# Reordering all engines of a cross-attention and mixture-of-experts kernel, with the products of zeros, the clearing of buffers and two loads placed anew

### Which function is being tuned?

```python
q = (layernorm(x) @ W_q)   # 16 heads, each of two halves q1, q2 of 8
k = (ctx @ W_k)            # likewise k1, k2
v = (ctx @ W_v)            # 16 heads of 8
s1 = q1 @ k1.T * SCALE + mask
s2 = q2 @ k2.T * SCALE + mask
attn = softmax(s1) - lam * softmax(s2)          # lam: one number for each head
out = rms_normalised(attn @ v) * rms_scale * 0.2
x = x + out @ W_o
t = layernorm(x)
gates = sigmoid(t @ expert_sel.T)               # 32 experts, the top 4 kept
h = relu(t @ keys[e]) * gate[e]                 # 64 wide for each expert
x = x + sum over e of h[e] @ values[e]
```

### Which lines change?

Five things are changed. GpSimd no longer clears `qm`; VectorE does it as its second to fourth instruction. The first mask tile arrives in two halves, the first ahead of the second x chunk. The transfer of `keys` (and all behind it in its queue) waits until the DMA into `qm[1]` has landed. The products of zeros are three times 1,536 columns at the start instead of three times 1,024, then single groups of 512 columns (`warm(n)`, `warm_end()`) in place of one of 1,024 and one of 1,536 and of two of 1,024 before the experts; four of the new ones stand among the attention steps and one behind them. The lists of TensorE, ScalarE and VectorE are written out in a new order.

```diff
@@ -45,8 +45,7 @@
 PIECE = 512
 KP = KW // PIECE
 
-START_WARM = (1024, 1024, 1536)
-WAIT_WARM = (1024, 1024)
+START_WARM = 1536
 ACT_HEADS = 2
 
 PAIRS = NU // 2
...
@@ -224,8 +223,9 @@
         def _(sp):
             sp.dma_start(x_all[:, tiles(0), :], x[:, tiles(0), :]).then_inc(x_in[0], 16)
             sp.dma_start(kqv_sb[:, 0:2 * P], kqv[:, 0:2 * P]).then_inc(wk_in, 16)
+            sp.dma_start(mask_sb[:, 0, 0:HP // 2, :], mask[:, 0, 0:HP // 2, :]).then_inc(mask_first, 16)
             sp.dma_start(x_all[:, tiles(1), :], x[:, tiles(1), :]).then_inc(x_in[1], 16)
-            sp.dma_start(mask_sb[:, 0, :, :], mask[:, 0, :, :]).then_inc(mask_in[0], 16)
+            sp.dma_start(mask_sb[:, 0, HP // 2:HP, :], mask[:, 0, HP // 2:HP, :]).then_inc(mask_in[0], 16)
             sp.dma_start(ctx_sb[1][:, :], ctx_last).then_inc(ctx_in[1], 16)
             sp.dma_start(mask_sb[:, 1, :, :], mask[:, 1, :, :]).then_inc(mask_in[1], 16)
             sp.dma_start(lam_in[:, :], lam_rows.to_broadcast([P, 4 * H * DH])).then_inc(lam_in_s, 16)
@@ -241,6 +241,7 @@
                     sp.dma_start(qm[i][j::NG, :, j, :], q_parts[i][j::NG, :, :]).then_inc(qm_in[i], 16)
 
             head_rows(1)
+            sp.wait_ge(qm_in[1], 16 * NG)
             sp.dma_start(ew[:, 0:KW], keys).then_inc(keys_in, 16)
             sp.dma_start(mask_sb[:, 3, :, :], mask[:, 3, :, :]).then_inc(mask_in[3], 16)
             sp.dma_start(spread[:, :], spread_in).then_inc(spread_in_s, 16)
@@ -264,10 +265,6 @@
                     r = slice(64 * b, 64 * b + 64)
                     ones = v_sb[c][r, :, :, :, b, DH:VB].rearrange("p t n j v -> p (t n j) v")
                     nc.gpsimd.memset(ones, 1.0).then_inc(v_init, 1)
-
-            pool.wait_ge(v_init, 3 * NC)
-            for i in range(1, NT):
-                nc.gpsimd.memset(qm[i][:, :, :, :], 0.0).then_inc(qm_clear, 1)
 
             def weights_low(w):
                 cols = slice(w * PIECE, (w + 1) * PIECE)
@@ -347,6 +344,8 @@
 
             def project_k(c, h):
                 pe.wait_ge(ctx_t_ok, c + 1)
+                if c == 0:
+                    pe.wait_ge(wk_in, 16)
                 if c:
...
@@ -429,6 +432,23 @@
                                        start=(g % 2 == 0 and o == 0), stop=True, skip_group_check=True)
                 mm.then_inc(pv_done, 1)
 
+            def open_banks():
+                pe.wait_ge(zeros_ok, 1)
+                for r in range(SR):
+                    keep_warm(START_WARM, sc_ps[r])
+                pe.matmul(sc_ps[SR - 1][:, 0:P], zeros[:, :], zeros[:, :], start=False, stop=True,
+                          skip_group_check=True).then_inc(seedable, 1)
+
+            def warm(n):
+                if n >= 2:
+                    pe.wait_ge(exped, n - 1)
+                if n == 1:
+                    pe.wait_ge(v_ok, 2)
+                keep_warm(4 * P, pt_ps[n % 2])
+
+            def warm_end():
+                keep_warm(4 * P, y_ps[1])
+
             def turn_selectors():
                 pe.wait_ge(sel_in, 16)
                 pe.wait_ge(x_t_ok, NC)
@@ -534,46 +554,46 @@
                                        skip_group_check=True)
                 mm.then_inc(used, 1)
 
-            pe.wait_ge(zeros_ok, 1)
-            for r in range(SR):
-                keep_warm(START_WARM[0], sc_ps[r])
-            pe.matmul(sc_ps[SR - 1][:, 0:P], zeros[:, :], zeros[:, :], start=False, stop=True,
-                      skip_group_check=True).then_inc(seedable, 1)
+            open_banks()
             turn_ctx(0)
-            keep_warm(START_WARM[1], pt_ps[0])
-            pe.wait_ge(wk_in, 16)
+            warm(0)
+            warm(0)
             project_k(0, 0)
+            project_k(0, 1)
+            warm(0)
             turn_x(0)
-            project_k(0, 1)
-            pe.wait_ge(wqv_in, 16)
+            warm(0)
             project_q(0)
             project_v(0)
-            keep_warm(START_WARM[2], pt_ps[0])
+            warm(0)
+            warm(0)
             scores(0)
             turn_ctx(1)
+            warm(0)
+            project_k(1, 0)
+            project_k(1, 1)
             turn(0)
             scores(1)
             turn(1)
-            project_k(1, 0)
-            project_k(1, 1)
             attend(0)
+            project_v(1)
             attend(1)
             turn(2)
             scores(2)
-            project_v(1)
+            turn(3)
             turn_x(1)
-            turn(3)
             attend(2)
+            project_q(1)
             attend(3)
+            turn_selectors()
             turn(4)
             scores(3)
-            project_q(1)
             turn(5)
             attend(4)
             attend(5)
             turn(6)
+            warm(7)
             scores(4)
-            turn_selectors()
             turn(7)
             attend(6)
             attend(7)
@@ -581,65 +601,83 @@
             scores(5)
             turn(9)
             attend(8)
+            warm(11)
             attend(9)
             turn(10)
             scores(6)
             turn(11)
             attend(10)
-            attend(11)
+            warm(12)
             turn(12)
             scores(7)
             turn_heads(0)
+            attend(11)
+            project_out(0)
             turn(13)
-            project_out(0)
             attend(12)
             attend(13)
             turn(14)
-            turn_norm(0)
+            warm(15)
             turn(15)
             attend(14)
+            turn_norm(0)
+            attend(15)
+            warm_end()
             logits(0)
-            attend(15)
             hidden(0)
             hidden(1)
             hidden(2)
-            keep_warm(WAIT_WARM[0], y_ps[1])
+            hidden(3)
             turn_gates(0)
-            keep_warm(WAIT_WARM[1], y_ps[1])
+            hidden(4)
             spread_gate(0)
-            hidden(3)
             spread_gate(1)
-            hidden(4)
+            hidden(5)
+            hidden(6)
+            spread_gate(2)
+            down(0)
+            down(1)
             turn_heads(1)
-            spread_gate(2)
             spread_gate(3)
+            spread_gate(4)
             project_out(1)
-            hidden(5)
-            down(0)
-            spread_gate(4)
-            hidden(6)
-            down(1)
+            down(2)
+            down(3)
             spread_gate(5)
+            down(4)
             hidden(7)
+            spread_gate(6)
             turn_norm(1)
...
@@ -690,7 +728,9 @@
                     act.wait_ge(seedable, 1)
                 if n >= SR:
                     act.wait_ge(shifted, n - SR + 1)
-                if g == 0:
+                if n == 0:
+                    act.wait_ge(mask_first, 16)
+                if n == 2 or (i and g == 0):
                     act.wait_ge(mask_in[i], 16)
                 nc.scalar.copy(sc_ps[n % SR][:, :].rearrange("p (a h k) -> p a h k", a=2, h=2),
                                mask_sb[:, i, 2 * g:2 * g + 2, :].unsqueeze(2).to_broadcast([P, 2, 2, P])).then_inc(seeded, 1)
...
@@ -754,87 +807,89 @@
                 nc.scalar.activation(hid[n % FR][:, :], h_ps[n % 3][:, :], ACT.Relu).then_inc(relu_done, 1)
 
             ctx_copy(0)
+            seed_mask(0)
             x_copy(0)
-            seed_mask(0)
             k_high(0)
+            seed_mask(1)
             q_high(0)
-            act.wait_ge(ctx_in[0], 16)
-            for j in range(ACT_HEADS):
-                one_head(j)
+            first_head_copies()
             q_high(1)
-            seed_mask(1)
             v_high(0)
+            ctx_copy(1)
             seed_mask(2)
-            ctx_copy(1)
             seed_mask(3)
             exponents(0)
+            exponents(1)
             seed_mask(4)
-            exponents(1)
             k_high(1)
             seed_mask(5)
+            v_high(1)
+            exponents(2)
             sums_out(1)
-            exponents(2)
-            seed_mask(6)
-            v_high(1)
+            out_weights()
             x_copy(1)
             exponents(3)
+            seed_mask(6)
+            q_high(2)
             seed_mask(7)
             sums_out(3)
+            q_high(3)
             exponents(4)
...
@@ -1076,6 +1131,13 @@
                 nc.vector.tensor_tensor(gpart[c][:, :, 1, :], gate[:, :, :], gpart[c][:, :, 0, :],
                                         ALU.subtract).then_inc(parts_done, 1)
 
+            def clear_heads(i):
+                nc.vector.memset(qm[i][:, :, :, :], 0.0).then_inc(qm_clear, 1)
+
+            def half_identity():
+                dve.wait_ge(ctx_in[0], 16)
+                nc.vector.tensor_copy(ident_h[:, :], ident).then_inc(ident_h_ok, 1)
+
             def apply_gate(n):
                 dve.wait_ge(relu_done, n + 1)
                 dve.wait_ge(g_done, n + 1)
@@ -1089,106 +1151,119 @@
                 nc.vector.tensor_tensor(xc, xc, y_ps[c][:, 0:CW], ALU.add).then_inc(y_sum, 1)
 
             nc.vector.memset(zeros[:, :], 0.0).then_inc(zeros_ok, 1)
```

(243 more changed lines are left out.)

### What did one profiled run look like?

The page is one execution under the profiler, slowest core; times in us unless marked ns, Lnnn a source line. Parts: engine busy times, 40 slices in busy tenths (PEclk is TensorE's granted clock), DMA queues, the critical chain, the costliest instruction groups (busy, mean ns, idle before and its releaser), DMA issues.

```text
span 120.0 us, 2365 instructions; the slowest of 8 cores (111.3 to 120.0 us)
## 1 busy us (share of the span) xinstructions
PE 108.7 (91%) x937; PEld 90.3 (75%) x937; DVE 63.0 (52%) x183; ACT 45.0 (38%) x100; POOL 18.0 (15%) x32
## 2 busy tenths in 40 slices
PE   6626949999999996999999999999999999999991
PEld 2205538899988985989898888986478887787790
DVE  0798875354500519547880449349679454452511
ACT  4104574424631663373755301523423234432000
POOL 7960300000000203038220300400000000000000
PEclk9975695555555555555555555557999999999999
DMA  3899316999000112000000000000000000001001
GB/s 85 234 270 260 119 20 75 327 285 309 0 0 0 25 27 35 11 0 5 0 0 0 5 0 0 0 0 0 0 5 0 0 3 0 5 0 44 0 0 44
DMA packets 5706, 6.58 MB, mean 55 GB/s; under 512 B 3552, under 2 KB 4736, under 8 KB 5440
## 3 DMA queue, kind: packets, MB, share of 16 engines
q1 hardware_dynamic: 5408, 6.05, 18.1%
q10 hardware_dynamic: 288, 0.40, 1.2%
HBM read 5.79 MB, written 0.26 MB: 50 GB/s over the span
## 4 chain that ended last, share of the span: by engine, by line
PE 79%; DVE 14%; DMA 2%; issue 2%; ACT 1%; DVEq 0%
PE bank L427 19%; PE bank L532 13%; PE bank L410 12%; PE bank L502 9%; PE bank L396 8%; PE bank L517 4%; PE bank L457 4%; PE bank L368 3%; DVE var L883 3%; DMA x_all<-in_x 2%; PE bank L352 2%; DVE shifted_sb L935 2%; DVE rowmax L926 2%; PE bank L358 1%; PE bank L345 1%
## 5 line engine op out<-in xcount | busy, mean ns | idle before, releaser
L427 PEld LDWEIGHTS bank<-v_sb,p_f 128*128 128x128 f32 x128 | 28.4, 333 | 0.5 <-issue 0.3
L427 PE MATMUL bank<-v_sb,p_f 128*128 128x36 f32 x128 | 28.1, 400 | 0.0
L410 PE MATMUL bank<-first_sb,shifted_sb 128*128 128x128 f32 x64 | 17.5, 429 | 2.2 <-DVE shifted_sb L935 2.2
L532 PE MATMUL bank<-ew,ghid 128*128 128x128 f32 x128 | 17.0, 280 | 0.0
L532 PEld LDWEIGHTS bank<-ew,ghid 128*128 128x128 f32 x128 | 15.3, 192 | 1.2 <-issue 1.1
L926 DVE TENSOR_REDUCE rowmax<-bank 128x8 f32<-128x512 f32 x16 | 11.0, 686 | 9.6 <-PE bank L396 9.6
L1084 DVE TENSOR_TENSOR ghid<-bank,hid 128x512 f32<-128x512 f32 x16 | 10.8, 688 | 9.6 <-PE bank L517 8.1
L410 PEld LDWEIGHTS bank<-first_sb,shifted_sb 128*128 128x128 f32 x64 | 13.4, 241 | 3.2 <-DVE shifted_sb L935 2.6
L754 ACT ACTIVATE hid<-bank 128x512 f32<-128x512 f32 x16 | 9.6, 597 | 11.9 <-PE bank L502 6.8
L396 PEld LDWEIGHTS bank<-k_hi,qm 32*128 32x128 f16 x256 | 9.9, 121 | 3.5 <-issue 2.4
L704 ACT ACTIVATE p_f<-bank 128x512 f32<-128x512 f32 x16 | 9.6, 597 | 7.2 <-PE bank L410 7.0
(11 more groups left out here) (125 smaller groups left out, 122.7 us busy)
## 6 DMA issues: line engine op xcount, KB each, us to landing
mask_sb<-in_mask SPq DMA_DIRECT2D x4, 512.0 KB, 8.1
ew<-in_keys SPq DMA_DIRECT2D x1, 1024.0 KB, 6.3
ew<-in_values SPq DMA_DIRECT2D x1, 1024.0 KB, 8.4
qm<-q_parts SPq DMA_DIRECT2D x12, 32.0 KB, 1.9
x_all<-in_x SPq DMA_DIRECT2D x2, 128.0 KB, 4.3
lam_in<-in_lam_rows SPq DMA_DIRECT2D x1, 256.0 KB, 8.8
spread<-in_spread SPq DMA_DIRECT2D x1, 256.0 KB, 6.7
out<-x_all SPq DMA_DIRECT2D x2, 128.0 KB, 1.7
```

Of the source, the lines that this page charges most:

```text
L410: mm = pe.transpose(pt_ps[n % 2][:, a * P:(a + 1) * P], shifted_sb[n % PR][:, a, :], ident)
L427: mm = pe.matmul(o_ps[:, o:o + 4 * VB], p_f[n % PR][:, a0:a0 + P], v_sb[c][:, t, 2 * g + p, :, :, :].rearrange("p j b v -> p (j b v)"), st ...
L532: mm = pe.matmul(y_ps[c][:, t * P:(t + 1) * P], ghid[n % FR][:, o:o + P], values_sb[:, f * P:(f + 1) * P], start=(f == 0 and t == 0), stop ...
```

### How fast was the old version?

| what | value |
|---|---|
| median of 3 runs | 121.83 us |
| the profiled execution's own time | 121.75 us |
| its span, slowest core (core 1) | 120.0 us |
| spans of all cores | 111.3 to 120.0 us |
| busy in the span: TensorE, VectorE, ScalarE, GpSimd | 91%, 52%, 38%, 15% |
| granted clock, core 1, 9 to 12 / 18 to 78 / 84 us to the end | 0.50 / 0.50 / 1.00 |
| granted clock, core 2, 0 to 30 / 36 to 75 / 78 us to the end | 1.00 / 0.50 / about 1.00 |
| core 2, idle of TensorE before the scores at 35.21 us | 2.59 us, ended by the DMA into qm |
| share of the chain that ended last: TensorE, VectorE, DMA | 79%, 14%, 2% |

### What did the forecast say?

The prediction took a stall in the head and TensorE's clock on the slowest core as the bounds: 121.8 - 3.0 (stall) - 5.5 (clock) + 1.0 (net zeros) = 114.3 us, range 106.5 to 119 us.

### Faster or slower?

Run time went down by 8.9%.

The kernel takes 114.26 us (median of 4 runs, 110.89 to 117.83) against 121.84 us. In two of those runs one core had a mean clock of 0.72 (117.44 and 117.83 us), in the other two none was under 0.78 (110.89 and 111.08 us); the ratio, 0.911 (0.907 to 0.915), compares the latter with the kernel before. The profiled execution is one of the former, at 117.44 us with a span of 115.6 us: its core 2 stood at 1.2 GHz from 16 us, among the first attention steps, to the experts. A core whose mean clock is under 0.75 is called a low core from here on; the bound is a convenience for counting.

A forecast was written before the change was run, and what follows sets the result against it.

The forecast's parts named there:

- the stall in the head: In the head, TensorE idles 3.31 us for the normalised x; moving GpSimd's clearing of qm to VectorE takes off 3.0 us.
- the experts taken as even: In the experts, the new order was given no gain or loss, since TensorE is busy there throughout.
- the clock term: Head and attention: shorter idle stretches and more zeros in the head hold TensorE's clock, 5.5 of core 1's 8.7 us lag.
- The zeros among the attention steps: Among and behind the attention steps, five new groups cost 2.3 us; columns removed before the experts save roughly 1.3 us.
- The fall behind the wait for qm stays: In attention, core 2's clock fall behind its wait for qm stays, as keys and values still precede those rows in the queue.

### Why the prediction came out right, and which of its steps did not

The forecast was 114.3 us, a range of 106.5 to 119 us and a chance of 0.88 for faster; the median is 114.26 us. The agreement to the digit is luck: the kernel took 111.0 us in the two runs in which no core had a mean clock under 0.75 (no low core, in what follows) and 117.6 us in the two in which one had, and the median of the four fell between. Direction and rough size were read rightly from one pair of numbers, core 1 ending 8.7 us behind core 2 at a mean clock of 0.701 against 0.816. Two steps were off, the price of the stall in the head and the experts taken as even, and in the sum two errors of about 1.8 us cancel: the clock term was that much too small, the stall's that much too large.

**The main cause of the measured gain** is TensorE's clock on the slowest core, and what holds it is the order of the work between the first scores and the first transpose of scores. There TensorE had idled 1.13 us for VectorE's subtraction. In the profiled execution of the kernel before, seven of eight cores were at 1.2 GHz for some or all of the stretch between 18 and 21 us, just behind that gap. Most recovered within microseconds, but with eight cores at least one stayed low through most of the attention steps (34 low cores of 144, one or more in each of 18 executions), and the slowest core is the kernel's time. The new order puts 512 columns of zeros and two projections of k into that gap.

With this alone (and ScalarE's copy of ctx drawn forward for it), the kernel before took 114.1 us in place of 121.5 (ratio 0.940, 0.932 to 0.949) and had one low core in 48. With the zeros and the projections alone taken out of the gap again, the changed kernel took 118.5 us in place of 111.0 and had 26 low cores in 72. That is 7.3 to 7.5 us of the 10.9 us between 121.8 and 111.0 us. Both differences leave out the executions of the filled kernels that had a low core; by the medians of all executions the gap is worth 7.1 us in the kernel before (114.4 us) and 4.3 us in the changed one (114.26 us). The counts rest on more: all kernels with the gap filled together had 8 low cores of 184, in 7 of 23 executions; those with it open had 73 of 256, in every one of 32. The filled gap makes the long fall rare and does not rule it out: in the changed kernel's profiled execution three of eight cores still fell between 13 and 17 us, and one of them, the slowest, stayed low to the experts. Why that one did and two others with nearly the same idle times (2.4 to 2.6 us for x, 0.25 us in the gap) did not, no run shows.

Point by point:

- *The clock term, 5.5 us for "shorter idle stretches and more zeros in the head".* The term was right in kind and, beside the 111.0 us, too small: 7.3 us from the one gap. Of the causes named, the shorter idle stretch was the right one, but not the one that the sum had looked at (the wait for the normalised x, at 6.7 to 10.0 us). The added zeros of the head were not needed for it: with those as before the kernel still took 110.5 and 111.4 us when no core was low (in 2 of 4 executions). Whether the gap needs its 512 columns of zeros or only the projections of k was not tried apart.
- *The head stall, 3.0 us off the chain.* This step failed in size. The forecast was that a small VectorE operation, held by GpSimd's clearing of qm, kept TensorE waiting, and that nearly all of that would come off. The mechanism is as told: the small VectorE operation went from 3.63 us to 0.17 us with the clearing moved, and back to 3.58 us with it moved back. But with the clearing alone moved the kernel before took 120.55 us in place of 121.77, 1.2 us (a difference within the scatter of single runs), since ScalarE then waited 2.35 us for the mask's DMA and TensorE 2.08 us behind it. With the clearing alone put back on GpSimd the changed kernel lost 1.3 us. The prediction saw the weights as the next limit of the head and not the mask, which stood fourth in the queue. The changed kernel still meets it: on core 2 the copy of x waited behind the mask's first half in ScalarE's list, and TensorE idled 2.61 us.
- *The zeros among the attention steps, +2.3 us, against 1.3 us taken out before the experts.* About right: without them the kernel took 1.7 us less (109.3 us, the median of four executions, against 111.0), or 0.34 us a group in place of 0.46. They bought no clock there: in the profiled executions with and without them every core stood at 0.50 from 36 to 66 us.
- *The fall behind the wait for qm stays.* Right: in the changed kernel every core was at 1.2 GHz behind it. The wait spread, from 2.6 to 2.8 us on the cores that had it before to 0.65 to 4.7 us after. It is longer on three cores (3.7 to 4.7 us), all of which had waited 2.4 to 2.6 us for x in the head. Keys held until the first rows had landed push values back, and the next rows of qm stand behind both in the queue; that the hold is what lengthens the wait there is an inference from the traces, which no run tried.
- *The expert order as even.* This step was off: from the first hidden product to the end a core took 40.1 us before on the slowest core and 38.6 after, 41.1 to 41.2 before on five others and 37.7 to 39.0 after. Some 1.2 us of it are the 2,048 columns of zeros taken out there (two groups on the timeline, 0.59 and 0.61 us), already in the sum; the other 0.3 to 2 us come with the new order. This was read from stage lengths only; no run took that order apart.

The parts add up roughly: 7.3 (the gap) + 1.2 (the clearing) + 1.5 or more (the experts with their zeros out) - 1.7 (the added zeros) = 8.3 us or more of 10.9. What is left, up to 2.6 us, lies in the earlier first scores (the mask in halves, x copied sooner) and in the rest of the attention order, and was not divided further.

The Trainium skill's page "TensorE: Matmul & The Clock Gate", Part 1, says that the clock gate has two levels, that throttled is the default and activity releases it, and that the watching is free-running, so that the same program meets it at different points. The traces agree on the levels (0.50 and 1.00) and on the variation: eight cores with one program fell at different times, and an eight-core kernel is timed by the unluckiest. A throttled start is not what they show: the granted clock is 1.00 on every core of the kernel before and of the changed one from 0 to 3 us.

### What carries over to other kernels?

Where TensorE's clock is in play, list for each core where its granted clock falls and what idle time stood just before, and fill that gap first with work that exists anyway; a gap of 1.1 us was worth about 7 us here, nearly all of it through the clock and not through the idle time itself. Count over executions and cores how often a core falls: a time that is the slowest of eight cores improves when the rare bad case gets rarer, and its median can lie between two values that no single run takes. When a stall is taken off the head, look for the next wait in the in-order list of the engine behind it before its full length is put in the sum.

### What did the runs show of the hardware?

- With the gap opened again in the changed kernel, a core that kept 2.4 GHz through its wait for qm finished in 87.5 us, where the three of the same execution that fell behind that wait took 104.3 to 107.1 us and the one that was low from 15 us on 115.9 us: the fall between 30 and 36 us costs at least 16.8 us against that core, more than all that this change brought. The four cores that idled 0.5 to 0.8 us there kept the clock, and those that idled 1.0, 1.5 and 2.3 us fell. A short wait is not enough by itself: in the changed kernel two cores idled 0.65 and 0.73 us there and fell too. What makes the difference stays open, and so does the question why only the kernel with the gap open had such cores (27 of 72).
- A TensorE that is busy without a break can stay at 1.2 GHz: on core 2 of the changed kernel it was busy for 24.00 of 24.00 us between 36 and 60 us, and the clock did not come back before the experts. The same kind of work does not always hold it down: in the kernel before, core 3 was at 0.50 from 18 to 24 us and at 1.00 from there to 36 us, and core 6 came back at about 38 us, both among attention steps. In the experts the clock came back on every core that was low. Their products stream 256 columns for each weight load against 36 in `attend`; that this is the reason was not tried.
- A VectorE operation on 128x2 elements (a TENSOR_SCALAR) was held while GpSimd's memsets ran (3.58 us, to the end of the third), and on another core of the same kernel one just like it for 1.73 us, to the end of the second. The TENSOR_TENSOR and SCALAR_TENSOR_TENSOR operations beside the third memset then took their usual 0.16 us. The Trainium skill's page "SBUF — State Buffer", section "SBUF: two separate sides", describes the port pair that the two engines share as an exclusive lock held for a whole instruction; a wait that ends as a memset ends agrees with it. Why one wait ran through the end of the second memset and the other did not, no run here shows.
